# First routing block and last attention batch of a two-layer transformer kernel: row normalisation moved to ScalarE, key rows filled by DMA, routing and front work reordered, two inverse roots in one chain

## What was changed

First block: the weight loads are issued from SyncE's queue instead of ScalarE's; VectorE makes roots for two batches at a time and ScalarE makes the normalised rows (`x*rstd + shift`); the routing runs in two phases of 16 tiles; the 1.0 rows of `ka` come from a 7-row table by DMA, and the two large memsets are gone. Routing: `mark` is split into `mark_tiles` and `mark_rows`, the second part of the marks is multiplied on VectorE in all cases, and the two halves of the marks are summed in PSUM by twice as many, half as wide matmuls. Last batch of an attention: the rows of batch 6 are made on VectorE at the start of the last unit but one, those of batch 5 on GpSimd two units earlier; phase 0's choice is placed in slot 6 (causal) instead of 11, its ranks in slot 5 instead of 2 and its marks in slot 6 instead of 3 of the last unit; behind the last unit come the marks' rows of phase 0, the output and front of batch 7, both choices, and both marks. Roots: where a batch is normalised twice, both roots are computed side by side from one chain.

```diff
 def deviations(nc, k, chain, tiles, twice):
-    n = tiles.stop - tiles.start
-    a, t, var, r, second = k.dev[:, 0:n], k.tmp[:, 0:n], k.mv[:, tiles, 1], k.rstd[:, tiles], k.rstd2[:, tiles]
-    chain.link(nc.vector.tensor_scalar(a, var, EPS, None, ALU.add))
-    last = inverse_root(nc, chain, r, a, t)
+    n, roots = tiles.stop - tiles.start, slice(0, 1 + twice)
+    a, t, y, var = k.dev[:, roots, 0:n], k.tmp[:, roots, 0:n], k.roots[:, roots, tiles], k.mv[:, tiles, 1]
     if twice:
-        chain.link(last)
-        chain.link(nc.vector.tensor_tensor(t, r, r, ALU.mult))
-        chain.link(nc.vector.tensor_tensor(t, t, var, ALU.mult))
-        chain.link(nc.vector.tensor_scalar(a, t, EPS, None, ALU.add))
-        chain.link(inverse_root(nc, chain, second, a, t))
-        last = nc.vector.tensor_tensor(second, second, r, ALU.mult)
-    return last
+        nc.vector.tensor_scalar(a[:, 1, :], var, 1.0 + EPS, EPS * EPS, ALU.mult, ALU.add)
+    chain.link(nc.vector.tensor_scalar(a[:, 0, :], var, EPS, None, ALU.add))
+    return inverse_root(nc, chain, y, a, t)
...
 def choose(nc, k, chain, r, j):
-        chain.link(tt(onehot[c], held, over_e(last), ALU.is_equal))
+        chain.link(tt(onehot[c], by_e(held), broadcast_rows(last, E), ALU.is_equal))
...
-    if alone:
-        chain.link(last_low)
-        for c, (low, high) in enumerate(marks):
-            last_high = tt(high, high, k.row_high[:, a:b].unsqueeze(2).to_broadcast([P, n, r.tiles]), ALU.mult)
-        last_high.then_inc(s.high_ready.h, 1)
+    chain.link(last_low)
+    for c, (low, high) in enumerate(marks):
+        last_high = tt(high, high, k.row_high[:, a:b].unsqueeze(2).to_broadcast([P, n, r.tiles]), ALU.mult)
+    last_high.then_inc(s.high_ready.h, 1)
+    chain.eng.wait_ge(*s.high_ready.at(j + 1))
+
+def mark_rows(nc, k, chain, r, j):
+    s, (a, b) = k.sig, r.phases[j]
+    n, row = b - a, k.rv[:, 14:16, a:b]
     for c in range(2):
-        last_row = tt(k.at_rank[:, c, a * P:b * P].rearrange("p (t r) -> p t r", r=P), broadcast_rows(k.row_names[c], n),
-                      row[:, c, :].unsqueeze(2).to_broadcast([P, n, P]), ALU.is_equal)
+        last_row = nc.vector.tensor_tensor(k.at_rank[:, c, a * P:b * P].rearrange("p (t r) -> p t r", r=P),
+                                           broadcast_rows(k.row_names[c], n),
+                                           row[:, c, :].unsqueeze(2).to_broadcast([P, n, P]), ALU.is_equal)
     last_row.then_inc(s.marks_ready.h, 1)
     chain.eng.wait_ge(*s.marks_ready.at(j + 1))
-
-def mark_high(pool, k, r, j):
...
 def occupants(pe, k, r, j):
-            mm = pe.matmul(k.PS[:, INV_BANK, c * 2 * r.tiles:(c + 1) * 2 * r.tiles], k.at_rank[:, c, t * P:(t + 1) * P],
-                           k.in_tile[c][:, 2 * r.tiles * t:2 * r.tiles * (t + 1)], start=(c == 0 and t == 0), stop=(c == 1 and t == NT - 1))
+            for part in range(2):
+                first = (2 * t + part) * r.tiles
+                mm = pe.matmul(k.PS[:, INV_BANK, c * r.tiles:(c + 1) * r.tiles], k.at_rank[:, c, t * P:(t + 1) * P],
+                               k.in_tile[c][:, first:first + r.tiles], start=(c == 0 and first == 0),
+                               stop=(c == 1 and t == NT - 1 and part == 1))
...
# attention, causal slots
-                "late0": 0, "late2": 6, "late_root": 0, "choose": 11, "ranks": 2, "mark": 3}
+                "late0": 0, "late2": 6, "late_root": 0, "choose": 6, "ranks": 5, "mark": 6, "f_rows": 0}
+        last_front = (11, 8, 11, 3, 8, 11)
# attention, slots of the one with the convolution
-                "late0": 0, "late2": 4, "late_root": 0, "choose": 7, "ranks": 2, "mark": 3}
+                "late0": 0, "late2": 4, "late_root": 0, "choose": 5, "ranks": 4, "mark": 5, "f_rows": 0}
+        last_front = (7, 5, 7, 3, 6, 7)
...
+        if u == U - 2:
+            events += [("f_rows", b - 1)]
+        if g == 3 and FIRST + 3 <= b < NB - 1:
+            events += [("f_T", b - 3), ("f_l", b - 3)]
+        fronts = []
+        if b == NB - 1 and g < 3:
+            names = (("f_T", 4),), (("f_l", 4), ("f_T", 5)), (("f_l", 5), ("f_T", 6), ("f_l", 6))
+            first = (0, 1, 3)[g]
+            fronts = [(name, FIRST + i, slot) for (name, i), slot in zip(names[g], last_front[first:])]
...
# attention, TensorE behind the last unit
-            ranks(pe, k, r, 1)
             occupants(pe, k, r, 0)
             for name in ("f_T", "f_l"):
                 tail(name, NB - 1)
-            occupants(pe, k, r, 1)
-            ranks(pe, k, r, 2)
-            occupants(pe, k, r, 2)
+            for j in (1, 2):
+                ranks(pe, k, r, j)
+            for j in (1, 2):
+                occupants(pe, k, r, j)
# attention, VectorE behind the last unit
             tail("o_T", U // 2 - 1)
-            dve.wait_ge(*s.gl_free.at(PHASES[1][1] // TB))
-            choose(nc, k, route, r, 1)
+            mark_rows(nc, k, route, r, 0)
             tail("out", NB - 1)
-            chain.link(front_moments(NB - 1))
-            chain.link(deviations(nc, k, chain, columns(B - 1), False))
-            dve.wait_ge(*s.gx_ready.at(B - 1))
-            front_rows(nc.vector, k, segments[-1].dst, B - 1)
-            mark(nc, k, route, r, 1, False)
-            dve.wait_ge(*s.gl_free.at(B))
-            choose(nc, k, route, r, 2)
-            mark(nc, k, route, r, 2, True)
+            front(NB - 1)
+            for j in (1, 2):
+                dve.wait_ge(*s.gl_free.at(PHASES[j][1] // TB))
+                choose(nc, k, route, r, j)
+            for j in (1, 2):
+                mark_tiles(nc, k, route, r, j)
+                mark_rows(nc, k, route, r, j)
             index(nc, k, route, r)
# attention, GpSimd
-                if g == 2 and f == B - 2:
+                if g == 0 and f == B - 2:
                     next_rows(b - 2)
-                    next_rows(b - 1)
-            for j in range(2):
-                mark_high(pool, k, r, j)
...
# first block
-        first_route = Routing(ffn0, ((0, NT),))
+        first_route = Routing(ffn0, ((0, NT // 2), (NT // 2, NT)))
...
+                def rows(i):
+                    act.wait_ge(s_roots, i // 2 + 1)
+                    for t in range(TB):
+                        n = i * TB + t
+                        ins = nc.scalar.activation(k.xn[:, n * P:(n + 1) * P], x[:, n * P:(n + 1) * P], ACT.Identity,
+                                                   scale=k.rstd[:, n:n + 1], bias=k.shift[:, n:n + 1])
+                    ins.then_inc(k.sig.gx_ready.h, 1)
+                for i in range(2):
+                    rows(i)
                 for i in range(B):
                     front_columns(nc, act, k, ffn0, i, GT_BANKS[i % 2])
+                    if i + 2 < B:
+                        rows(i + 2)
                     front_scores(nc, act, k, 8, i, GL_BANK)
...
-                for i in range(B):
-                    dve.wait_ge(*k.sig.x_landed[i].at(16))
-                    chain.link(moments(nc, k, chain, x, i))
-                    chain.link(deviations(nc, k, chain, columns(i), False))
-                    front_rows(nc.vector, k, x, i)
-                dve.wait_ge(*k.sig.gl_free.at(B))
-                choose(nc, k, route, first_route, 0)
-                mark(nc, k, route, first_route, 0, False)
+                for i in range(0, B, 2):
+                    pair = columns(i, 2)
+                    for half in range(2):
+                        dve.wait_ge(*k.sig.x_landed[i + half].at(16))
+                        chain.link(moments(nc, k, chain, x, i + half))
+                    chain.link(deviations(nc, k, chain, pair, False))
+                    nc.vector.scalar_tensor_tensor(k.shift[:, pair], k.mv[:, pair, 0], -1.0, k.rstd[:, pair],
+                                                   ALU.mult, ALU.mult).then_inc(s_roots, 1)
+                for j in range(2):
+                    dve.wait_ge(*k.sig.gl_free.at((j + 1) * B // 2))
+                    choose(nc, k, route, first_route, j)
+                    mark_tiles(nc, k, route, first_route, j)
+                    mark_rows(nc, k, route, first_route, j)
...
-                pool.memset(k.ka[32:64, :, :, :, :], 1.0).then_inc(s_ones, 1)
-                pool.wait_ge(s_ones, 1)
-                pool.memset(k.ka[96:128, :, :, :, :], 1.0).then_inc(s_ones, 1)
-                pool.wait_ge(s_ones, 2)
-                mark_high(pool, k, first_route, 0)
```

More of the change, by code:

```diff
@@ L67 @@
 XT_BANK, H_BANK, YT_BANK, Y_BANK = 0, 2, 6, 7
-RANK_BANK, INV_BANK = 3, 5
+RANK_BANKS, INV_BANK = (3, 3, 0), 5
 PHASES = ((0, 20), (20, 28), (28, 32))
@@ L153, in deviations @@
 def deviations(nc, k, chain, tiles, twice):
-    n = tiles.stop - tiles.start
-    a, t, var, r, second = k.dev[:, 0:n], k.tmp[:, 0:n], k.mv[:, tiles, 1], k.rstd[:, tiles], k.rstd2[:, tiles]
-    chain.link(nc.vector.tensor_scalar(a, var, EPS, None, ALU.add))
-    last = inverse_root(nc, chain, r, a, t)
+    n, roots = tiles.stop - tiles.start, slice(0, 1 + twice)
```

(92 more changed lines are left out.)

26 lines of the change are left out of this document (5 added, 21 removed).

## The program it belongs to

```python
x = x + 0.5 * moe0(layernorm(x))          # 8 experts, top 2, 256 places each
x = x + attention0(layernorm(x))          # 16 heads, keys from a strided convolution
x = x + 0.5 * moe0(layernorm(x))
x = x + 0.5 * layer1_ffn(layernorm(x))    # causal attention + 16 experts, top 2, 512 places each
x = x + causal_attention1(layernorm(x))
x = x + 0.5 * layer1_ffn(layernorm(x))

# inside layer1_ffn the input is normalised again: layer_norm(layernorm(x), ln1_w, ln1_b)
# routing of a moe, over all 4096 rows in order:
logits = xf @ Wg
first  = argmax(logits); second = argmax(logits without first)
place  = rank of the row among those that chose the same expert (cumulative sum over rows);
         a row whose place is beyond the capacity is dropped
```

## The kernel as it stood

| | us |
|---|---|
| median of 3 runs | 2073.99 |
| the profiled execution's own time | 2075.3 |
| its span | 2073.6 |
| TensorE busy, share of the span | 1589.3, 77% |
| VectorE busy | 1360.5, 66% |
| GpSimd busy | 1142.2, 55% |
| ScalarE busy | 949.6, 46% |
| last index of the routing in the first block, start | 85.02 |
| last index of the routing after the first attention, start | 479.06 |
| last index of the routing after the last attention, start | 1850.35 |
| start of the transposes of batches 1, 2, 3, 4 in the first block | 30.29, 33.79, 37.30, 40.81 |

### Its profile

How to read it: one execution, slowest core, us unless ns; L and a number is a source line. 1 busy time by engine, 2 the same in 40 slices (tenths; PEclk the granted TensorE clock), 3 DMA queues, 4 the chain that set the end, 5 groups by cost and what they waited for, 6 DMA issues and landing times. The chain is left out here.

```text
span 2073.6 us, 44357 instructions
## 1 busy us (share of the span) xinstructions
PE 1589.3 (77%) x16623; PEld 891.7 (43%) x16623; DVE 1360.5 (66%) x3198; ACT 949.6 (46%) x2007; POOL 1142.2 (55%) x1801
## 2 busy tenths in 40 slices
PE   3356888865487899963887499999999999638863
PEld 3242333334254455632333255555555555424321
DVE  9527988864578778766321488887888777663214
ACT  1123667632145576741221156676777776512221
POOL 4146777424366666433676466556566764336762
PEclk9985999977578899975898679999999999958986
DMA  6143323203433232201333333233232333013335
GB/s 208 49 123 93 105 71 95 76 18 92 122 91 101 69 92 85 82 17 38 92 86 81 96 98 119 76 95 95 78 103 80 102 90 90 17 39 86 76 74 145
DMA packets 224340, 178.66 MB, mean 86 GB/s; under 512 B 30377, under 2 KB 213045, under 8 KB 223744
## 3 DMA queue, kind: packets, MB, share of 16 engines
q1 hardware_dynamic: 208704, 155.25, 25.3%
q0 software_dynamic: 10240, 17.96, 4.3%
q10 hardware_dynamic: 5184, 2.63, 0.4%
HBM read 104.34 MB, written 72.35 MB: 85 GB/s over the span
## 5 line engine op out<-in xcount | busy, mean ns | idle before, releaser
L886 DVE TENSOR_REDUCE mx<-PS 128x2 f32<-128x512 f32 (+3 forms) x1408 | 783.2, 611 | 201.4 <-PE PS L560 159.6
L743 ACT ACTIVATE pt<-PS 128x512 f32<-128x512 f32 (+2 forms) x1408 | 661.3, 537 | 306.1 <-PE PS L560 243.6
L576 PE MATMUL PS<-ka,qa 52*128 52x256 bf16 (+3 forms) x2048 | 480.4, 307 | 71.3 <-DVE mx L886 53.1
L685 PE MATMUL PS<-qa,ka 55*128 55x512 bf16 (+3 forms) x1792 | 463.8, 319 | 16.1 <-DMA qa<-nm 14.1
L630 PE MATMUL PS<-pt,vs 128*32 128x512 f32 (+3 forms) x3584 | 345.9, 479 | 0.0
L560 PE MATMUL PS<-mask_q,identh 64*128 64x64 bf16 x3072 | 314.6, 192 | 0.0
L560 PE MATMUL PS<-mask_k,identh 64*128 64x64 bf16 x3072 | 306.6, 190 | 0.0
L685 PEld LDWEIGHTS PS<-qa,ka 55*128 55x128 bf16 x1792 | 166.2, 94 | 257.8 <-issue 128.9
L560 PEld LDWEIGHTS PS<-mask_q,identh 64*128 64x128 bf16 x3072 | 257.8, 98 | 30.5 <-issue 6.9
L560 PEld LDWEIGHTS PS<-mask_k,identh 64*128 64x128 bf16 x3072 | 248.8, 96 | 48.1 <-issue 2.6
L1016 POOL CAST nm<-nm 16x128 bf16<-16x128 f32 x128 | 36.2, 283 | 378.4 <-ACT nm L775 359.1
(11 more groups left out here) (243 smaller groups left out, 2403.5 us busy)
## 6 DMA issues: line engine op xcount, KB each, us to landing
pt<-in_f_w SPq DMA_DIRECT2D x96, 256.0 KB
qa<-q_parts SPq DMA_DIRECT2D x256, 96.0 KB, 2.3
ka<-k_parts SPq DMA_DIRECT2D x192, 96.0 KB, 2.3
q_parts<-parts SPq DMA_DIRECT2D x32, 384.0 KB, 2.9
k_parts<-parts SPq DMA_DIRECT2D x24, 384.0 KB, 2.6
xn_rows<-xn SPq DMA_DIRECT2D x32, 256.0 KB, 2.3
xn<-y_rows SPq DMA_DIRECT2D x32, 256.0 KB, 3.1
hid<-y_rows SPq DMA_DIRECT2D x32, 256.0 KB, 3.6
```

What stands on the lines that cost most here:

```text
L576: mm = pe.matmul(PS[:, bank, i * n:(i + 1) * n], k.qa[rows, b % 2, g, h // 2, qb * P:(qb + 1) * P], k.ka[rows, b % 2, g, h // 2, 0:n], sta ...
L685: mm = pe.matmul(PS[:, bank, i * n:(i + 1) * n], k.ka[rows, b % 2, g, h // 2, kb * P:(kb + 1) * P], k.qa[rows, b % 2, g, h // 2, q0:S], st ...
L743: nc.scalar.activation(k.pt[:, u % 2, at[c]:at[c] + len(heads) * n], PS[:, SC_BANK + c % RING, 0:len(heads) * n], ACT.Exp, scale=SCORE_SCA ...
L886: nc.vector.tensor_reduce(out, PS[:, MX_BANK + t % RING, 0:len(heads) * n] .rearrange("p (h n) -> p h n", n=n), AX.X, ALU.max).then_inc(s. ...
```

## Measured

Change in run time: -3.6%.

The changed kernel takes 1996.94 us (median of 9 runs, 1991.82 to 2006.17) against 2071.59 us (median of 10 runs of the kernel before, 2063.77 to 2078.0): 0.9642 of the time before, 95% interval 0.9623 to 0.966, or 74.7 us less. Forecast were 41 us less, 2033 us in a range of 2020 to 2047.

The account below looks back on a forecast made before the run. Barriers behind each routing's last index were taken as the bound, with VectorE bounding the first block. Savings of 22 (first block), 17 (attention tails) and 2 (roots) sum to 41 us: predicted 2033 us, range 2020 to 2047.

Parts of the forecast that it names:

- First block, 22 us forecast: First block, VectorE the bound: last index of the routing at about 63 instead of 85.02, 22 us less.
- some 12.7 us in which VectorE's small operations stand beside GpSimd's memsets go: First block: VectorE's small root operations stretch while GpSimd's two memsets run; without the memsets some 12.7 us of that go.
- the front (rows, transposes and logits of a batch) then runs at TensorE's 3.5 us cadence: First block: front runs at TensorE's 3.5 us cadence of transposes, copy and logits from about 13 us, ending near 41.
- half of the routing hides under it: First block: two-phase choice hides half of choice and marks, 8.75 us of mark rows among them, under the front.
- Both roots in one chain save about 2 us at the start of the second attention: Start of the second attention: computing both roots in one chain saves about 2 us.
- TensorE stands 7.88 and 10.80 us waiting for front rows of GpSimd; that wait goes, since batch 6 moves to VectorE: Attention tails: TensorE's waits of 7.88 and 10.80 us for GpSimd's front rows go, since batch 6 moves to VectorE early.
- Net 4 us in the first attention and 6 to 7 in each causal one, 17 together: Three attention tails: net gain of 4 us in the first attention, 6 to 7 in each causal one, together 17.
- about 3 us were to come back: Attention tails: about 3 us lost again, because phase 0's choice, behind batch 6's rows on VectorE, holds up the ranks.
- the tail behind the last unit was to grow by 2 to 5 us: Behind the last unit: VectorE's chain takes over 5.55 us of mark rows, loses about 5 us of stretching, grows 2 to 5.

## Looking back

### Why the prediction was right in its direction and wrong in its size

The main cause of the 74.7 us is that engines which work in order lost waits that held up more than the engine that stood: TensorE's waits for GpSimd's rows in the last unit but one of three attentions (32.1 us with what follows them), VectorE's root chains in front of the max reductions of the second attention (23.1 us with the start of that block), and, in the first block (22.7 us), two small VectorE operations that stood beside GpSimd memsets, together with rows and routing that VectorE did one after the other. With the old root chain put back alone the kernel took 2025.4 us instead of 1996.9, with one batch's rows back on GpSimd 2022.9, with the memsets back 2013.4.

**First block, 22 us forecast, 22.7 us measured: right in its time, its parts tested in part.** It was said that some 12.7 us in which VectorE's small operations stand beside GpSimd's memsets go, that the front (rows, transposes and logits of a batch) then runs at TensorE's 3.5 us cadence, and that half of the routing hides under it. After the change the transposes of the front start at 18.10, 21.60, 25.11 and 28.62 us, 3.51 apart, and the last index starts at 62.33 us, forecast 63. The front's last logits are copied at 43.39 us, forecast near 41, and the first phase of the routing runs from 29.03 us on, beside the front. With the memsets put back in the changed kernel that index came at 72.59 us, 10.3 us later; two operations of 0.17 us took 4.23 and 6.94 us. The other 12.4 us, the rows on ScalarE and the routing in two phases, agree with the trace but were not taken apart by a run. The Trainium skill, in "SBUF — State Buffer", section "Who interferes with whom", says that VectorE in its two-port modes and GpSimd take a shared port pair for a whole instruction and that the other one is blocked until it ends. The rows agree: the operation of 6.94 us starts 0.01 us after a memset of 6.92 us and ends 0.03 us after it. That the operation was in a two-port mode no run shows.

**"Both roots in one chain save about 2 us at the start of the second attention": wrong, and the largest miss.** The old chain put back cost 28 us (2025.38 against 1996.94), and the new chain alone in the kernel before saved 13 to 23 us. Its 2 us are the price of one chain: 19 instructions became 9, and with GpSimd silent the chain shrank from 3.7 to 1.65 us. The step missed two things. First, at the start of the block the chain stands more than once; there the kernel after gains 5.3 us, since the second of these chains also ran beside GpSimd (555.37 to 561.43 before, 6.1 us, against 3.1 us). Second, the same chain stands three more times in units of batches 0, 1 and 2, as the first event behind the first max reduction of its unit. VectorE works in order, so the other reductions wait for it, TensorE waits for their banks, and because TensorE also works in order the score matmuls and ScalarE's exponentials behind them wait too: 6.33 us idle on ScalarE before, 0.79 after. These three places gave 6.5, 6.1 and 5.2 us. In the 12 us from the start of the first of these chains the granted clock was 0.74 before and 1.00 after. The chain there shrank from 6.8 to 1.65 us, which is more than its steps: the old one reached into GpSimd's splits of queries and keys, where single steps took 1.0 to 1.2 us instead of 0.16. With the new chain moved into that time its 8 linked steps took 4.6 us and the kernel was 26 us slower, with losses of 2.9 to 4.6 us at six places. The chains were longer by 15.8 us there and the places lost 23.5, so the later slot may cost something of its own. The same section of the Trainium skill says that a VectorE instruction with two inputs in SBUF contends with a GpSimd instruction that reads SBUF; the 1.21 us square `tmp<-rstd` is such an instruction and ends 0.01 us after the 0.61 us cast with which GpSimd's split begins, so the trace agrees.

**"TensorE stands 7.88 and 10.80 us waiting for front rows of GpSimd; that wait goes, since batch 6 moves to VectorE": right that it goes, incomplete in the reason.** No wait of TensorE for GpSimd's rows is left there. But the wait stood ahead of the transposes of batch 5, whose rows GpSimd made in the same unit as those of batch 6 (903.62 to 912.11 us for both, in the second attention). It goes because batch 5's rows are made two units earlier; batch 6's move to VectorE keeps a second wait away, since its transposes stand in that unit now. With batch 6's rows put back on GpSimd alone, waits of 4.24, 4.98 and 3.81 us came back and the kernel took 2022.9 us, 26 us more. The earlier rows of batch 5 were not undone alone.

**"Net 4 us in the first attention and 6 to 7 in each causal one, 17 together": mis-sized by half.** Measured are 7.7, 14.1 and 10.3 us, 32.1 together. Three parts of this sum were off. First, the wait was priced at its length only. Behind it the four transposes took 1.12 us and not 0.66, and between the last two `osb` (ScalarE's copies at the end of each pair of units) of the second attention the granted clock was 0.68 (after: 1.00) and TensorE was busy 6.6 us longer. The last attention had the same wait and the same instructions, but a granted clock of 0.82: its stretch was 3.9 us shorter, all of it busy time of TensorE, which accounts for the difference between the 14.1 and the 10.3 us that two equal waits gave back. From 909 to 919 us, just behind the wait of the second attention, the granted clock was 0.50, the lower of its two levels (1.2 GHz). With one batch's rows put back on GpSimd the second attention shows 4.98 us of wait, 9.7 us of time and a granted clock of 0.61. The Trainium skill, in "TensorE: Matmul & The Clock Gate", section "HAM oscillation — how this bites in real kernels", describes how a stall of TensorE can lower its clock for the work behind it; the trace agrees, by the 0.50 behind the wait. Second, about 3 us were to come back because the choice of phase 0 holds up the ranks; TensorE waited 1.73 us in the second attention and 0.20 in the last, because the comparison that writes the one-hot rows takes 0.70 us instead of 1.56 us over 320 elements. That line of the diff was read and not priced. Writing it the old way cost 10 us (2007.3), 3.3 us of it in each causal last unit. Third, the tail behind the last unit was to grow by 2 to 5 us; it grew by 0.6 us in each causal attention (34.4 to 35.0 us from the reciprocal to the index), but by 5.2 us in the first one (23.8 to 29.0). The same faster comparisons stand in the tail four times; what they and the waits for GpSimd that are gone are worth there was not measured by itself.

**The range.** It was built around one price for each piece of work taken away. By the traces 34.3 us were missed (75.3 less 41): 21.1 at the root chains and the start of their block, 15.1 at the ends of the attentions, 0.7 in the first block, less 2.6 us elsewhere.

**What stays open.** The medians with the old chain, the moved chain, the rows back on GpSimd and the memsets back lie 16 to 28 us above the changed kernel while their spans lie 18 to 22 us above it; the changed kernel was not timed beside them, so each of these prices is good to some 6 us only. Of the 9.7 us behind one batch's rows, 6.6 us appear as longer busy time of TensorE at the lower clock and 4.98 us as the wait; they overlap with idle time elsewhere, and their exact shares stay open. Of the first block's 22.7 us, 12.4 were not taken apart, and neither the earlier rows of batch 5 nor the new order of the marks was tried alone.

### What to carry to other kernels

A short chain of tiny operations is priced by what stands behind it on its in-order engine, at every place where it is issued: list all call sites of a helper that the diff shortens, and look in each at who is idle while it runs. A wait of TensorE in the middle of dense matmuls cost up to twice its length in two attentions and 2.7 times in the third (4.24, 4.98 and 3.81 us of wait, 8.0, 9.7 and 10.4 us of time), so look at the granted clock behind a wait before you price it at the bracket in its row. Check also which batch the waiting instruction belongs to: two moves can be needed to be rid of one wait. Tiny VectorE steps are best placed where GpSimd is silent: the same eight linked steps took 1.65 us in one slot and 4.6 us five slots later.

### What the runs showed of the hardware that was not expected

- A comparison of 320 elements into a bf16 tile took 1.56 us when its output was written through a transposed view and 0.70 us when the output was written in its own order and the fp32 input was read transposed; 0.70 and 0.39 us over 128 elements in the first block. The output's order costs more here than the input's.
- The new chain in the slot of GpSimd's splits had its instructions, nearly all of 0.16 to 0.17 us with GpSimd silent, at 0.17, 0.46, 0.80 or about 1.0 to 1.1 us; those that were stretched ended together with a GpSimd instruction.
- Waits of equal length left different clocks behind: with 10.79 and 10.80 us of wait and the same 185 TensorE instructions, the granted clock between the last two outputs of an attention was 0.68 in one and 0.82 in another, and these stretches were 3.9 us apart. Around a wait of 4.98 us it was 0.61.
- Beside a GpSimd memset of 6.92 us, VectorE's statistics instructions kept their 0.86 us, and a one-input operation on 4 to 8 elements per partition took 6.94 us.
